# A first graph convolution's weight product moved into the prologue, with an elementwise stage at the border

## The diff under test

The prologue loads `W1`, and with each of the first 49 batches of the histogram PE transposes one normalised block, ACT copies the transposed block to SBUF, PE multiplies it with `W1`, and ACT writes the product to `acc`. The normalised rows stay in `xn` for the mixer. The scaling by `dinv` reads `acc` in place. Behind conv0 one stage replaces the two: DVE computes `acc * dinv + b1`, ACT computes `relu(. * dinv)`, SP stores the groups of seven blocks, and the fold's two products run on PE meanwhile, with their copies on ACT after blocks 21 and 35.

```diff
-def stage_mix0_fold(nc, k, wq, wout_t):
...
-def stage_gcn_dense(nc, k, name, acc, w, bias, table):
...
+                sp.dma_start(w_sb[:, :, :], w.rearrange("(c p) n -> p c n", p=P)).then_inc(w_there, 16)
...
-                    nc.vector.tensor_scalar(acc[:, b, 0:D], xn[:, b, :], k.dinv[:, b:b + 1], None, ALU.mult).then_inc(scaled, 1)
+                    nc.vector.tensor_scalar(acc[:, b, 0:D], acc[:, b, 0:D], k.dinv[:, b:b + 1], None, ALU.mult).then_inc(scaled, 1)
...
+                def turn_rows(b):
+                    pe.wait_ge(normed, b + 1)
+                    if b >= 2:
+                        pe.wait_ge(projected, b - 1)
+                    for c in range(2):
+                        last = nc.tensor.transpose(psC[:, b % 2, c * P:(c + 1) * P], xn[:, b, c * P:(c + 1) * P], k.ident[:, :])
+                    last.then_inc(xt_turned, 1)
+
+                def project(b):
+                    pe.wait_ge(xt_copied, b + 1)
+                    for c in range(2):
+                        last = nc.tensor.matmul(psC[:, b % 2, D:2 * D], xt[:, b % 2, c * P:(c + 1) * P], w_sb[:, c, :], start=(c == 0), stop=(c == 1))
+                    last.then_inc(made, 1)
...
+                pe.wait_ge(w_there, 16)
                 per = P // BATCH
                 for n in range(BATCHES):
                     g = n // per
+                    if n < NB:
+                        turn_rows(n)
                     pe.wait_ge(hot_ready, n + 1)
...
                     last.then_inc(histed, 1)
+                    if n < NB:
+                        project(n)
...
+                for b in range(AHEAD):
+                    normalise(b)
+                for n in range(BATCHES):
+                    if n < NB:
+                        act.wait_ge(xt_turned, n + 1)
+                        nc.scalar.activation(xt[:, n % 2, :], psC[:, n % 2, 0:D], ACT.Copy).then_inc(xt_copied, 1)
+                    if n + AHEAD < NB:
+                        normalise(n + AHEAD)
+                    if n % per == 0 and n:
+                        move(n // per - 1)
+                    if n % per == 7 and n > per and n // per - 1 < TAIL_GROUP:
+                        move_turned(n // per - 1)
+                    if n < NB:
+                        act.wait_ge(made, n + 1)
+                        act.wait_ge(normed, n + 1)
+                        nc.scalar.activation(acc[:, n, 0:D], psC[:, n % 2, D:2 * D], ACT.Copy).then_inc(projected, 1)
...
+def stage_border(nc, k, acc, bias, table, wq, wout_t):
...
+            @block.sync
+            def _(sp):
+                sp.dma_start(b_sb[:, :], on_all(bias)).then_inc(b_there, 16)
+                sp.dma_start(wo_sb[:, :, :], wout_t.rearrange("(g p) c -> p g c", p=P)).then_inc(w_there, 16)
+                sp.dma_start(wq_sb[:, :, :], wq.rearrange("(g p) c -> p g c", p=P)).then_inc(w_there, 16)
+                for g in range(NG):
+                    sp.wait_ge(scaled, (g + 1) * CG)
+                    sp.dma_start(in_blocks(table)[:, g * CG:(g + 1) * CG, :], acc[:, g * CG:(g + 1) * CG, 0:D]).then_inc(stored, 16)
+                sp.wait_ge(stored, 16 * NG)
+
+            @block.vector
+            def _(dve):
+                dve.wait_ge(b_there, 16)
+                for b in range(NB):
+                    nc.vector.scalar_tensor_tensor(out=acc[:, b, 0:D], in0=acc[:, b, 0:D], scalar=k.dinv[:, b:b + 1], in1=b_sb[:, :],
+                                                   op0=ALU.mult, op1=ALU.add).then_inc(biased, 1)
+
+            @block.scalar
+            def _(act):
+                for b in range(NB):
+                    act.wait_ge(biased, b + 1)
+                    nc.scalar.activation(acc[:, b, 0:D], acc[:, b, 0:D], ACT.Relu, scale=k.dinv[:, b:b + 1]).then_inc(scaled, 1)
+                    if b == 3 * CG:
+                        act.wait_ge(made, 4)
+                        nc.scalar.activation(a1[:, :, :], pa[:, :, :], ACT.Copy).then_inc(copied, 1)
+                    if b == 5 * CG:
+                        act.wait_ge(folded, 1)
+                        nc.scalar.activation(k.mix[:, :, :], pm[:, :, :], ACT.Copy).then_inc(kept, 1)
```

More of the change, by code:

```diff
@@ L800, with stage_prologue @@
 EDGE_ROW = 3 * P + 1
-def stage_prologue(nc, k, edges, tile_last, tile_src, steps_dst, x, acc, xn, table, to_clear):
+def stage_prologue(nc, k, edges, tile_last, tile_src, steps_dst, x, w, acc, xn, table, to_clear):
     with ExitStack() as ctx:
@@ L837, in stage_prologue @@
         mean, var, dev, rstd, t, lower = (sb(n, [P, NB]) for n in ("mean", "var", "dev", "rstd", "t", "lower"))
+        w_sb = sb("w", [P, 2, D])
+        xt = sb("xt", [P, 2, D])
         diag = got_srcf
@@ L848, in stage_prologue @@
                                                                                             "totalled", "inverted", "dinv_root"))
+        w_there, xt_turned, xt_copied, made, projected = (sem(n) for n in ("w_there", "xt_turned", "xt_copied", "made", "projected"))
         dinv_done, scaled, scaled_act, stored, dst_kept = (sem(n) for n in ("dinv_done", "scaled", "scaled_act", "stored", "dst_kept"))
@@ L1002, in _ @@
                 dve.wait_ge(weighed, 2)
-                w = k.weight[:, :]
-                then(nc.vector.tensor_copy(parts[:, :, 1], w))
+                then(nc.vector.tensor_copy(parts[:, :, 1], k.weight[:, :]))
                 settle()
-                then(nc.vector.tensor_tensor(rest[:, :], w, parts[:, :, 1], ALU.subtract))
+                then(nc.vector.tensor_tensor(rest[:, :], k.weight[:, :], parts[:, :, 1], ALU.subtract))
                 settle()
@@ L1035, in _ @@
                 dve.wait_ge(dinv_done, 1)
-                dve.wait_ge(normed, NB)
+                dve.wait_ge(projected, NB)
                 for b in range(DVE_GROUPS * CG):
-                    nc.vector.tensor_scalar(acc[:, b, 0:D], xn[:, b, :], k.dinv[:, b:b + 1], None, ALU.mult).then_inc(scaled, 1)
+                    nc.vector.tensor_scalar(acc[:, b, 0:D], acc[:, b, 0:D], k.dinv[:, b:b + 1], None, ALU.mult).then_inc(scaled, 1)
                 dve.wait_ge(totalled, 1)
@@ L1133, in move_turned, with normalise @@
                     nc.scalar.activation(turned_sums[:, g % 2, :, :].rearrange("p q d -> p (q d)"), psA[:, g % 2, 0:2 * P], ACT.Copy).then_inc(sums_moved, 1)
+                def normalise(b):
+                    nc.scalar.activation(xn[:, b, :], acc[:, b, 0:D], ACT.Identity, scale=rstd[:, b:b + 1], bias=lower[:, b:b + 1]).then_inc(normed, 1)
+                AHEAD = 6
+                per = P // BATCH
                 act.wait_ge(normable, 1)
[L1136 to L1142, removed]
+                for b in range(AHEAD):
[14 more added lines that the diff above has]
+                        nc.scalar.activation(acc[:, n, 0:D], psC[:, n % 2, D:2 * D], ACT.Copy).then_inc(projected, 1)
+                move(SG - 1)
+                for g in range(TAIL_GROUP, SG):
+                    move_turned(g)
                 act.wait_ge(inverted, 1)
@@ L1145, in _ @@
                 act.wait_ge(dinv_done, 1)
-                act.wait_ge(normed, NB)
+                act.wait_ge(projected, NB)
                 for b in range(DVE_GROUPS * CG, NB):
-                    nc.scalar.activation(acc[:, b, 0:D], xn[:, b, :], ACT.Copy, scale=k.dinv[:, b:b + 1]).then_inc(scaled_act, 1)
+                    nc.scalar.activation(acc[:, b, 0:D], acc[:, b, 0:D], ACT.Copy, scale=k.dinv[:, b:b + 1]).then_inc(scaled_act, 1)
+def stage_border(nc, k, acc, bias, table, wq, wout_t):
+    with ExitStack() as ctx:
+        sb, ps, sem = allocators(nc, ctx, "border")
+        b_sb = sb("b", [P, D])
+        wq_sb = sb("wq", [P, 4, D])
+        wo_sb = sb("wo", [P, 4, D])
+        a1 = sb("a1", [P, 4, D])
+        pa = ps("pa", [P, 4, D])
+        pm = ps("pm", [P, 2, D])
+        b_there, w_there, biased, scaled, stored = (sem(n) for n in ("b_there", "w_there", "biased", "scaled", "stored"))
+        made, copied, folded, kept = (sem(n) for n in ("made", "copied", "folded", "kept"))
+        with nc.Block() as block:
+            @block.sync
[24 more added lines that the diff above has]
+                        nc.scalar.activation(k.mix[:, :, :], pm[:, :, :], ACT.Copy).then_inc(kept, 1)
+            @block.tensor
+            def _(pe):
+                pe.wait_ge(w_there, 32)
+                for g in range(4):
+                    nc.tensor.matmul(pa[:, g, :], k.dots[:, g, :], wo_sb[:, g, :], start=True, stop=True).then_inc(made, 1)
+                pe.wait_ge(copied, 1)
+                for c in range(2):
+                    for g in range(4):
+                        last = nc.tensor.matmul(pm[:, c, :], wq_sb[:, g, c * P:(c + 1) * P], a1[:, g, :], start=(g == 0), stop=(g == 3))
+                last.then_inc(folded, 1)
@@ L3331, in gps_two_layers @@
             xn = rows[:, :, 0:D]
-            stage_prologue(nc, k, a["edges"], a["tile_last"], a["tile_src"], steps_dst, a["x"], acc, xn, table[0], to_clear)
```

(4 more changed lines are left out.)

## What the kernel has to compute

```python
def gcn_conv(x, src, dst, ew, W, b, n):
    x = x @ W
    ...
    norm = dinv[src_l] * ew_l * dinv[dst_l]
    out = jax.ops.segment_sum(norm[:, None] * x[src_l], dst_l, num_segments=n)
    return out + b
...
h = gcn_conv(x, src, dst, edge_weight, W1, b1, n)
h = jax.nn.relu(h)
out = gcn_conv(h, src, dst, edge_weight, W2, b2, n)
...
xn = _layernorm(x, axis=-1)
x = x + _L0_gnn_ref(xn, ...) + _L0_mix_ref(xn[None], ...)[0]
```

## Baseline

| what | value |
|---|---|
| median of 3 runs | 6550.4 us (6547.23 to 6562.23) |
| the profiled execution: its own time, and its span | 6550.68 us, 6549.0 us |
| PE, DVE, ScalarE (ACT), GpSimd (POOL) busy over the span | 68%, 60%, 35%, 55% |
| prologue: the one-hot tiles, DVE L986, x832 | 135.8 us busy |
| prologue: the histogram, PE L1100, x832 | 30.4 us busy |
| prologue: normalising on ACT, L1138, x49 | 24.8 us busy, seven in 3.54 us |
| prologue: back-to-back transposes of 128x128, PE L1070 to L1072 | 0.21 us from one start to the next, later 0.11 us |
| fold: its two copies on DVE, L564 and L566 | 1.22 us and 0.69 us |
| dense: product, PE L652, x196 (4 instructions for a block) | 53.3 us busy |
| dense: transposes, PE L645, x98 (2 for a block) | 20.5 us busy |
| conv0 and conv1: one gather on POOL, L157 | 0.95 us, the next 0.30 us later |

### Its profile

One profiled execution on the slowest core, in us unless ns is written; L12 is line 12 of the kernel. 1 busy time (PEld: TensorE's weight loads), 2 busy tenths in 40 slices (PEclk: granted clock), 3 DMA queues, 4 the chain that ended last, 5 costly groups with the idle time before them and its releaser, 6 DMA issues. The chain is left out here.

```text
span 6549.0 us, 83147 instructions
## 1 busy us (share of the span) xinstructions
PE 4479.6 (68%) x16388; PEld 3012.2 (46%) x16389; DVE 3943.3 (60%) x13248; ACT 2282.8 (35%) x7991; POOL 3610.3 (55%) x3642
## 2 busy tenths in 40 slices
PE   2477777655555676996557777775366666678798
PEld 2355555444444464664324444443244444434566
DVE  9655566455555564334467777777478788765110
ACT  1233333100000022221157777775345455533222
POOL 0477777357777722221567777753777777600232
PEclk5688888777777787998767777776667776788899
DMA  3333333233333332323554444432544444432221
GB/s 133 108 110 110 111 111 111 74 104 104 104 103 103 103 101 90 80 68 87 160 157 117 115 115 117 115 97 65 116 127 129 129 128 128 113 121 76 64 34 27
DMA packets 409516, 681.61 MB, mean 104 GB/s; under 512 B 88120, under 2 KB 292388, under 8 KB 407665
## 3 DMA queue, kind: packets, MB, share of 16 engines
q0 software_dynamic: 181552, 458.16, 26.8%
q1 hardware_dynamic: 213536, 213.17, 10.4%
q10 hardware_dynamic: 14112, 6.90, 0.5%
HBM read 557.34 MB, written 108.96 MB: 102 GB/s over the span
## 5 line engine op out<-in xcount | busy, mean ns | idle before, releaser
L2043 POOL DMA_INDIRECT gat_rows<-table,src_idx x1664 | 1648.0, 990 | 598.2 <-issue 446.4
L157 POOL DMA_INDIRECT conv_rows<-table,tile_src x1568 | 1500.6, 957 | 813.3 <-issue 469.4
L2106 PE MATMUL gat_bank<-gat_rows,gat_hot 128*128 128x264 f32 (+1 forms) x3328 | 1319.0, 536 | 554.1 <-DVE acc L1975 378.2
L191 PE MATMUL conv_part<-conv_rows,conv_hot 128*128 x3328 | 1090.5, 496 | 695.6 <-POOLq L150 630.7
L191 PEld LDWEIGHTS conv_part<-conv_rows,conv_hot 128*128 128x128 f32 x3328 | 820.7, 255 | 974.0 <-issue 817.7
L228 DVE TENSOR_TENSOR acc<-acc,conv_part 128x256 f32 x1664 | 701.4, 421 | 843.9 <-PE conv_part L191 719.7
L2106 PEld LDWEIGHTS gat_bank<-gat_rows,gat_hot 128*128 128x128 f32 x3328 | 759.7, 256 | 896.4 <-DVE acc L1975 575.2
L2150 ACT ACTIVATE gat_rows<-gat_rows 128x64 f32<-128x64 f32 (+1 forms) x4160 | 1164.4, 366 | 0.1
L1975 DVE TENSOR_TENSOR acc<-acc,gat_bank 128x264 f32 (+1 forms) x1664 | 703.1, 423 | 370.9 <-PE gat_bank L2106 216.6
L215 DVE TENSOR_SCALAR conv_hot<-iota,lane,weight 128x128 f32<-128x128 f32 x1664 | 448.0, 358 | 5.7 <-PEq L91 5.7
L1413 ACT ACTIVATE mid_xt<-mid_pt 128x512 f32<-128x512 f32 x49 | 29.1, 596 | 1089.6 <-PE mid_pt L1250 1089.4
(11 more groups left out here) (560 smaller groups left out, 5950.1 us busy)
## 6 DMA issues: line engine op xcount, KB each, us to landing
gat_rows<-table,src_idx POOLq DMA_INDIRECT x1664
conv_rows<-table,tile_src POOLq DMA_INDIRECT x1568, 2.8
experts_w<-in_L_ffn_w SPq DMA_DIRECT2D x16, 1024.0 KB
table<-acc SPq DMA_DIRECT2D x14, 896.0 KB, 8.3
xn_rows<-xn SPq DMA_DIRECT2D x14, 896.0 KB, 4.2
gat_rec<-record SPq DMA_DIRECT2D x52, 160.2 KB
experts_x<-slots SPq DMA_DIRECT2D x8, 1032.0 KB
slots<-prep_zeros SPq DMA_DIRECT2D x8, 1024.0 KB
```

Source lines behind the costliest of these rows:

```text
L157: nc.gpsimd.indirect_dma_start(out=rows[:, t % RINGT, :], out_offset=None, in_=table, in_offset=bass.IndirectOffsetOnAxis(ap=k.tile_src[:, ...
L191: nc.tensor.matmul(part[j % BANKS][:, 0:D], hot[:, h, j, :], rows[:, bass.ds(slots[j], 1), :].rearrange("p a d -> p (a d)"), start=True, s ...
L2043: nc.gpsimd.indirect_dma_start(out=rows[:, s % SLOTS, :], out_offset=None, in_=table, in_offset=bass.IndirectOffsetOnAxis(ap=k.src_idx[:, ...
L2106: nc.tensor.matmul(bank[s % BANKS][:, 0:ROW], hot[:, s // G % 2, s % G, :], rows[:, s % SLOTS, :], start=True, stop=True).then_inc(multipl ...
```

## Measured

New time over old: 0.9904, so faster.

| | kernel before | changed kernel |
|---|---|---|
| median | 6553.5 us (6547.2 to 6562.2, 4 runs) | 6491.3 us (6485.2 to 6498.2, 4 runs) |
| ratio | | 0.9904, 95% interval 0.9887 to 0.9922 |
| the profiled execution, its span | 6550.68 us, 6549.0 us | 6498.2 us, 6496.5 us |
| end of conv0's last instruction | 1254.9 us | 1256.0 us |
| first gather of conv1 | 1353.6 us | 1289.3 us |

A forecast was written before the change was run, and what follows sets the result against it. The border was taken as a chain of stages, its new pace set by ScalarE's relus, and the prologue as bound by DVE for most batches: 6550.4 - 63 (border) + 4 (prologue) = 6491 us, range 6481 to 6504 us.

The forecast's parts named there:

- a start of 5.7 us: Start of the new border stage: like the dense stage's idle 4.7 us and about 1 us more.
- 49 relus at 0.45 us: New border: ScalarE's relus, slowest of three, 0.40 us each, 0.45 us with a wait for DVE, 22 us in all.
- 6.3 us for the last store and barrier: End of the border, before conv1's first gather: the last store and the barrier stay at 6.3 us.
- 1 us for the start: Prologue: 1 us added to the kernel's time for the start, with the product now in the histogram batches.
- 3 us for batches in which PE is late: Prologue: 3 us added for batches where PE is late; DVE stays the bound for most.
- 63 us for a border gain: Between conv0's last instruction and conv1's first gather: 36 us instead of 98.7 us, 63 us less.
- The other side: Prologue: unhidden PE and ScalarE round delays DVE 1.6 us in each of 49 batches, 78 us; kernel 6565 us; slower: chance 0.02.

## Looking back

### Why the prediction was right

**The main cause.** The change takes 65 us out of a stretch in which the next stage waits for all of it: from the end of the first convolution to the first gather of the second (the border), 98.7 us became 33.3 us. With the product in the prologue but the old border, which multiplied by a unit matrix instead, the kernel took 6552.5 us against 6550.7 us (ratio 1.0002, 0.9993 to 1.0012), with a border of 102.4 us. With the new border alone and the product left out altogether it took 6484.4 us, with a border of 34.5 us. So the gain lies in the border. It has three parts. The fold (the mixer's two small products), run as its own stage again, made the border 13.2 us longer, with the start and the end of that stage in it. Relu and scaling put on DVE instead of ScalarE made it 10.7 us longer. The remaining 41.5 us (65.4 - 13.2 - 10.7) are in the main the transposes, the product and DVE's third pass over each block: with both elementwise passes on DVE the 49 blocks took 32.3 us where the old stage took 71.0 us, 38.7 us less. Each part was put back alone, and no run put back two at once, so the split holds to about 2 us. In the prologue, where DVE sets the pace, the product cost 1 to 1.5 us.

**The border.** The prediction summed a start of 5.7 us, 49 relus at 0.45 us, 2 us for the fold's two copies and 6.3 us for the last store and barrier: 36 us. The trace has 6.2, 19.4 (49 at 0.40 us), 1.6 and 5.6 us, with 0.5 us until ScalarE begins: 33.3 us. The term that was mis-sized is the relu: 0.05 us a block were added for its wait on DVE, and there was none, since DVE, at 0.40 us a block and half a microsecond ahead, never let ScalarE idle. The Trainium skill, page "ScalarE: Activation LUTs", section "What ACT_TABLE_LOAD costs", gives 186 ns plus 0.833 ns an element, 93 ns for a pointer operand, and an overlap of 93 ns. For 256 elements with a pointer scale that makes an estimate of 492 ns for one and 399 ns from one to the next. The trace agrees: 493 ns on average for the like instruction in the old prologue, 497 ns for the relus of the border, and 0.40 us from one to the next.

**The prologue.** The prediction put PE's whole work of a batch (histogram, transposes and product) at 2.6 us at the lower clock, level with DVE's 2.6 us, expected the busier PE to get the higher clock for part of the time, and added 4 us: 1 us for the start and 3 us for batches in which PE is late. The direction was right and the term too large. The granted clock rose from 0.50 to 0.77 over the 150 us. At the full clock PE waited 0.85 us of each batch for DVE. At 1.2 GHz PE needed 2.97 us for a batch, because each of the product's four passes took 0.47 us (1.87 us from the product's start to the next transpose), not the 0.40 us summed, and the histogram 0.68 us, not 0.59 us. The 0.40 us came from a row of the first convolution that ran partly at the higher clock (granted 0.59 from 247 to 254 us), so the prediction had PE level with DVE where it was 0.4 us a batch over. What kept this from costing time was that PE caught up behind, at 2.2 us a batch and less, and that DVE has two buffers of one-hot tiles; no run with one buffer was made. DVE waited for PE 1.5 us in all, at the first two batches (0.7 us in the kernel before), and the batches' span grew by 0.5 to 1.3 us over four traces with this prologue. The first gather of the first convolution came 1.5 us later on average over four traces of each prologue. The Trainium skill, page "TensorE: Matmul & The Clock Gate", section "What's actually happening", says that the throttled state is the default and that activity releases it. The mean agrees: it rose with PE's busy time, from 43 to 115 us of 150.

**The sum.** Both sizes were off the same way: 63 us for a border gain of 65.4 us, and 4 us for a price of 1 to 1.5 us. That makes 59 us forecast and 64.3 us at the first gather of the second convolution. The medians of the whole kernel are 62 us apart, with an interval of 51 to 74 us (0.9922 and 0.9887 of 6553.5 us). That the forecast of 6491 us met the measured 6491.3 us to a fraction of a us is luck: the difference was forecast 3 us too small, and the kernel before measured 6553.5 us beside the changed one instead of the 6550.4 us that the sum began with.

**The other side.** The feared case was that the round of transpose, copy, product and copy comes into each batch, for 1.6 us each. It did not: PE issued the product behind the histogram of the same batch, and the next transpose behind that, so the round ran within the time that PE used to wait for DVE: DVE was busy for 144.1 of 150 us (145.0 before).

**What the prediction left open.** It took the 71 us of the old dense stage as one piece and didn't say which engine set them. It was neither alone. With half the product left out the stage took 60.9 us, with DVE's last pass left out 61.2 us. So PE and DVE need 61 us each, and the other 10 us are waits on each other. That changes nothing in the sum, since the whole stage went.

### What to carry to other kernels

A linear product that stands between two stages, with every other engine waiting, can be nearly free in a stage that another engine bounds, if the product commutes with what lies between. What remains at the border is then one pass per engine, and two engines in a row cost the pace of one (0.40 us a block here, where both have that pace), not the sum (0.66 us a block with both passes on DVE). Before counting on the idle engine, price its work at the lower clock and look how many buffers the bounding engine has: here the work was over the limit at 1.2 GHz (2.97 against 2.6 us), and the stretches at 2.4 GHz, with two buffers between the engines, made up for it. Take a price at the lower clock from a stretch whose granted clock is 0.50 throughout. And small work that runs alone, like the fold (13.2 us, 0.2% of the kernel), can be put beside elementwise work, on engines that this leaves idle.

### What the runs showed that was not expected

- PE's clock went up and down inside the prologue while its load stayed the same: 1.00 from 74 to 87 us, with PE busy for 9.8 of 13 us, and 0.57 from 87 to 95 us, with PE on the same batches. The drop came after a stretch in which PE was busy for three quarters of the time.
- Two engines whose paces are equal (61 us each for the old dense stage) took 71 us together, although the stage had four buffers between its steps; to relieve either one brought the same 10 us.
- The bias of 128 KB landed 4.5 us after its issue where two loads of 512 KB were issued right behind it (issue at 1257.7 us, DVE starts at 1262.2 us), and 3.0 us after it where it was alone (1271.3 to 1274.3 us). That the loads behind it make the 1.4 us is not shown, as no run changed their order.
